# Transposed probabilities copied two heads at a time, one pair by ScalarE and one by VectorE

## The chip, the cores and the metric

The kernel runs on one core of one Trainium2 chip. The metric is the device time of one execution in microseconds (us); three runs of the kernel before took 2209.78, 2209.39 and 2207.82 us, median 2209.39.

## The reference

For each of 16 graphs of 512 nodes with 512 features there are two layers, each added to its input and layer-normalised. The first picks one of four expert matrices by a router, multiplies, and batch-normalises over the graphs that took the same expert. The second, in which the change lies, is attention with 16 heads of 32 features and the adjacency matrix as bias (it stands for both encodings, so it enters twice):

```python
q, k, v = (split_heads(x @ W.T) for W in (Wq, Wk, Wv))
a = jnp.einsum('bhnd,bhmd->bhnm', q, k) * scale + (adj + adj)[:, None]
a = jnp.where(row_nonzero, a, -jnp.inf)
p = jax.nn.softmax(a, axis=-1)
o = jnp.einsum('bhnm,bhmd->bhnd', p, v)
x = layernorm(x + o.reshape(B, N, D) @ Wo.T)
```

## The kernel before

The first layer takes the first 430 us of the span and is not touched. The attention stage runs the 16 graphs ("batches", b) one after the other. A batch has 16 steps (s): four groups of four heads (s // 4), and in each group the four tiles of 128 query rows (s % 4). A step handles the four heads of its group for one row tile. The order of the work is written out by hand for each engine, in program order; engines meet at semaphores only.

In step s TensorE issues the following, in this order. First come three of the four scores of step s+1 (`scores`, L630; each 128x512 in a PSUM bank of its own). Then the first half, six matmuls, of the one projection tile that the table SLOTS gives to this step (K, Q, V or output, L615). In the first step of a group the reciprocals of the row sums of the group before are spread by four transposes (`spread_recip`, L653); they write the first of the two banks in which transposed probabilities are collected. Then comes the fourth score of step s+1, which uses the bank of the first one and so waits until VectorE has taken the maximum of that (semaphore s_max). In even steps the product of the probabilities with V follows, for two row tiles at once (`weigh_v`, L645). Then the probabilities of heads 0 and 1 are transposed, each by four 128x128 transposes into one PSUM bank (`prob_transpose`, L661). In steps 5 to 8 the next batch's rows are transposed here (`y_rows`, L587), into a bank that must have been read by VectorE, and in steps 8 to 10 tiles of x (L595). The second half of the projection follows, and last heads 2 and 3 are transposed into the same two banks. In steps 8 and 9 (`late`) the whole projection comes after heads 2 and 3.

The two banks are t_bank[0] and t_bank[1]. Before, head j goes to bank j % 2, and each bank is copied to `probT` by an instruction of its own, on 128x512 elements. ScalarE copies heads 0 and 1 always, head 2 in all steps but 8 to 15 of the last batch, and head 3 in steps 1, 4, 5 and 6 (ACT_COPIES_3); VectorE copies the rest, at the start of the step that follows. TensorE waits for each bank apart: head 2 for the copy of head 0, head 3 for that of head 1, and in the next step head 0 for the copy of head 2 and head 1 for that of head 3 (`t_bank_freed`). Two counters, pT_act and pT_dve, carry this, and functions work out how far each has counted at a given step.

ScalarE in step s: the copy of the reciprocals in the first step of a group, a tile of x in steps 8 and 9, the copies of heads 0 and 1, the exponentials of heads 0 and 1 of step s+1 (L886), its copies of heads 2 and 3, the projection of this step, the exponentials of heads 2 and 3.

VectorE in step s: its copies of the step before (L1194), the bias and row maximum of three scores of step s+1 (`bias_and_max`, L1180), in steps that follow a K or Q projection the low half of it (`stage_low`, L959), the fourth maximum, and then what the layer norms, the residuals and the output of a group need (L1138, L1145, L1153, L1210, L1220). Steps 2 to 9 hold most of the latter.

In the first batch the four output projections are missing (steps 1, 2, 3, 5), and in the last one the eight projections of a next batch (steps 8 to 15).

Of the kernel before, what the change touches and what calls it, by code (L numbers as in the profile page):

```python
# [18 lines left out]
P = 128  # L19
# [3 lines left out]
F32 = mybir.dt.float32  # L23
# [36 lines left out]

ACT_COPIES_3 = (1, 4, 5, 6)


def act_copies(b, s):

    return [j for j in range(J) if j < 2 or (j == 2 and not dve_copies_2(b, s)) or (j == 3 and s in ACT_COPIES_3)]


def dve_copies_2(b, s):

    return b == B - 1 and s >= STEPS // 2


def copies_act(b, s, n=0):

    return sum(len(act_copies(step // STEPS, step % STEPS)) for step in range(b * STEPS + s)) + n


def copies_dve(b, s):

    return J * (b * STEPS + s) - copies_act(b, s)


def x1_tile(b, t):
# [9 lines left out]
def need(eng, sem, count):  # L94

    if not isinstance(count, int) or count > 0:
        eng.wait_ge(sem, count)
# [6 lines left out]
def gnn_program(nc, x, adj, adj_t, router_wt, router_b, expert_w, bn_gamma, bn_beta, WqT, WkT, WvT, WoT, out):  # L104
# [11 lines left out]
    with ExitStack() as ctx:  # L116
# [8 lines left out]

        bank = [ctx.enter_context(nc.psum_tensor(f"bank{i}", [P, 512], F32)) for i in range(8)]

# [161 lines left out]
        dense_bank = (bank[3], bank[7])  # L289
        t_bank, pv_bank = bank[4:6], bank[6]  # L290

        def by_block(ps):

            return ps[:, :].rearrange("p (h n) -> p h n", n=P)
# [228 lines left out]
        def _(pe):  # L523
# [109 lines left out]
            def weigh_v(b, s, par):  # L633

                g, t = s // NT, s % NT
                if s == 1:
                    pe.wait_ge(v_done, NT * b + NT)
                if t == 1:
                    need(pe, o_norm, G * b + g)
                pe.wait_ge(pT_act, copies_act(b, s + 1))  # L640
                pe.wait_ge(pT_dve, copies_dve(b, s + 1))
                for mt in range(NT):
                    for j in range(J):
                        c = (g * J + j) * HD
                        ins = mm(pv_bank[j * HD:(j + 1) * HD, (t - 1) * P:(t + 1) * P], v[:, par, mt, c:c + HD],  # L645
                                 probT[:, j, mt, :], start=(mt == 0), stop=(mt == NT - 1), skip_group_check=True)
                ins.then_inc(pv_ps, 1)

            def spread_recip(b, g):

                pe.wait_ge(wide_done, G * b + g + 1)
                for t in range(NT):
                    ins = nc.tensor.transpose(t_bank[0][:, t * P:(t + 1) * P],  # L653
                                              recip_wide[:, J * t:J * t + J, :].rearrange("p a d -> p (a d)"),
                                              ident[:, :])
                ins.then_inc(r_ps, 1)

            def prob_transpose(b, s, j):
                pe.wait_ge(exp_done, 64 * b + J * s + j + 1)
                for mt in range(NT):  # L660
                    ins = nc.tensor.transpose(t_bank[j % 2][:, mt * P:(mt + 1) * P],  # L661
                                              prob[:, s % 2, j, mt * P:(mt + 1) * P], ident[:, :])
                ins.then_inc(p_ps, 1)

            def t_bank_freed(n, b, s):

                if s > 0:
                    by_act = n + 2 in act_copies(b, s - 1)
                else:
                    by_act = n + 2 in act_copies(b - 1, STEPS - 1)  # L670
                if by_act:
                    need(pe, pT_act, copies_act(b, s))
                else:
                    need(pe, pT_dve, copies_dve(b, s) - (1 if n == 0 else 0))

# [18 lines left out]
            def batch(b, par, first, last):  # L694

                reader = [(freed[SLOTS[s][0]], NT * b + SLOTS[s][1] + 1) for s in (STEPS - 2, STEPS - 1)]
                for s in range(STEPS):
# [28 lines left out]
                    if group_end:  # L726
                        t_bank_freed(0, b, s)
                        spread_recip(b if s else b - 1, s // NT - 1 if s else G - 1)
# [8 lines left out]
                    if group_end:  # L737
                        pe.wait_ge(r_sb, G * b + s // NT)
                    if not group_end:
                        t_bank_freed(0, b, s)  # L740
                    prob_transpose(b, s, 0)
                    if late and s % 2 == 1:
                        next_scores((3,))
                    t_bank_freed(1, b, s)
                    prob_transpose(b, s, 1)
# [15 lines left out]
                    if last and s == STEPS - 1:  # L761
                        pe.wait_ge(s_max, 64 * B)
                        dense("o", b, 2, range(NT - 1), last_o_bank[2])
                    pe.wait_ge(pT_act, copies_act(b, s, 1))
                    prob_transpose(b, s, 2)
                    pe.wait_ge(pT_act, copies_act(b, s, 2))
                    prob_transpose(b, s, 3)
# [6 lines left out]
            iterations(batch)  # L774
            pe.wait_ge(pT_dve, copies_dve(B, 0) - 1)
            spread_recip(B - 1, G - 1)
# [7 lines left out]
        def _(act):  # L784
            def copy(dst, src, scale=1.0):
                return nc.scalar.activation(dst, src, ACT.Copy, scale=scale)  # L786
# [102 lines left out]

            def copy_probT(b, s, j):  # L890
                act.wait_ge(p_ps, 64 * b + J * s + j + 1)
                copy(probT[:, j, :, s % 2 * P:(s % 2 + 1) * P], by_block(t_bank[j % 2])).then_inc(pT_act, 1)

            def copy_recip(b, g):
                act.wait_ge(r_ps, G * b + g + 1)
                need(act, oT_lo, G * b + g)
                copy(recip[:, :], t_bank[0][:, :]).then_inc(r_sb, 1)

# [16 lines left out]
            def batch(b, par, first, last):  # L915
                for s in range(STEPS):
# [6 lines left out]
                    if s in XT_EARLY and not last:  # L923
                        xT_high(b + 1, XT_EARLY[s], xT_bank[XT_EARLY[s]])
                    copy_probT(b, s, 0)
                    copy_probT(b, s, 1)
                    if s in OT_STEPS and not (first and s == 0):
# [3 lines left out]
                    if ahead:  # L931
                        exp(nb, ns, 0)
                        exp(nb, ns, 1)
                    if 2 in act_copies(b, s):
                        copy_probT(b, s, 2)
                    if 3 in act_copies(b, s):
                        copy_probT(b, s, 3)
                    kind, i, rel = SLOTS[s]
# [15 lines left out]
        def _(dve):  # L954
# [236 lines left out]

            def copy_probT(b, s, j):
                dve.wait_ge(p_ps, 64 * b + J * s + j + 1)
                nc.vector.tensor_copy(probT[:, j, :, s % 2 * P:(s % 2 + 1) * P],  # L1194
                                      by_block(t_bank[j % 2])).then_inc(pT_dve, 1)

# [48 lines left out]
            def batch(b, par, first, last):  # L1245
                for s in range(STEPS):
# [3 lines left out]
                    gb, gg = (b, s // NT - 1) if s > 0 else (b - 1, G - 1)  # L1250
                    if s > 0 and dve_copies_2(b, s - 1):
                        copy_probT(b, s - 1, 2)
                    if s > 0 and s - 1 not in ACT_COPIES_3:
                        copy_probT(b, s - 1, 3)
                    elif s == 0 and not first:
                        copy_probT(b - 1, STEPS - 1, 3)
                    if ahead:
# [34 lines left out]
            iterations(batch)  # L1292
            copy_probT(B - 1, STEPS - 1, 2)
            copy_probT(B - 1, STEPS - 1, 3)
            weigh(B - 1, G - 1)
# [44 lines left out]
```

## Time and profile before

| | before |
|---|---|
| median of three runs | 2209.39 us |
| span of the profiled execution | 2207.8 us |
| TensorE busy (matmuls) | 2118.2 us, 96% |
| VectorE busy | 1585.9 us, 72% |
| ScalarE busy | 1565.0 us, 71% |
| copies of probabilities, ScalarE | 824, mean 594 ns |
| copies of probabilities, VectorE | 200, mean 685 ns |

The profile gives one execution. Its page has no time of that execution beside the span; the span runs from the first to the last instruction and is 1.6 us below the median of the runs. Busy time of an engine counts its instructions, not its waits; matmuls are pipelined, so one matmul is longer than the distance to the next. In a timeline each row has the start in us from the span's start, the duration, the engine, the line, the operation, what it writes and reads, and how many like it were merged into the row; in brackets stands how long the engine was idle before it and what ended that. "bank" stands for every PSUM bank.

### The profile page before, as it was taken

How to read it: one execution, taken by the hardware profiler on the slowest of the kernel's cores; microseconds unless marked ns; L12 is line 12 of the kernel's file. 1: busy time of each engine (PE TensorE's matmuls, PEld its weight loads, DVE VectorE, ACT ScalarE, POOL GpSimd, SP SyncE). 2: the span in 40 equal slices, each digit the busy share in tenths (PEclk: the TensorE clock that was granted, in tenths of full speed). 3: DMA queues.
4: the chain of work that ended last, by engine and by line, in shares of the span. 5: the costliest groups of instructions: out<-in, count | busy, mean ns of one | idle time of the engine just before them, and what ended most of it. 6: DMA issues, size and time to landing. Idle time of an engine off the chain costs nothing.

```text
span 2207.8 us, 42446 instructions
## 1 busy us (share of the span) xinstructions
PE 2118.2 (96%) x14627; PEld 1686.4 (76%) x14627; DVE 1585.9 (72%) x4020; ACT 1565.0 (71%) x3501; POOL 301.9 (14%) x659
## 2 busy tenths in 40 slices
PE   6999999689999999999999999999999999999996
PEld 5778887467777777777777777777777777777774
DVE  5887877366767676767676868686868686868675
ACT  3544443187878787878787878787878787878784
POOL 0000000110202020202020202020202020202011
PEclk9999999799999999999999999999999999999999
DMA  6444342687777777777777777777778777777761
GB/s 234 158 158 155 123 162 80 125 143 128 141 134 138 129 139 132 138 129 140 136 136 132 134 136 134 134 135 134 135 133 136 136 134 132 136 136 133 134 100 45
DMA packets 149008, 297.18 MB, mean 135 GB/s; under 512 B 14514, under 2 KB 14546, under 8 KB 148690
## 3 DMA queue, kind: packets, MB, share of 16 engines
q1 hardware_dynamic: 137490, 256.97, 62.1%
q0 software_dynamic: 11328, 37.76, 6.2%
q8 instruction: 110, 1.80, 0.4%
q14 instruction: 80, 0.66, 0.1%
HBM read 110.12 MB, written 50.33 MB: 73 GB/s over the span
## 4 chain that ended last, share of the span: by engine, by line
PE 68%; issue 14%; ACT 8%; DVE 7%; DMA 1%; POOL 0%; SPq 0%; DVEq 0%; ACTq 0%; POOLq 0%
PE bank L615 26%; PE bank L661 16%; PE bank L645 11%; PE bank L630 9%; ACT prob L886 4%; PE bank L535 2%; ACT probT L786 2%; DVE prob L1180 2%; PE bank L552 2%; DVE z L1145 1%; PE bank L653 1%; PE bank L587 1%; DVE st_ln L1138 1%; DMA qp<-stage_q 1%; ACT v L860 1%
## 5 line engine op out<-in xcount | busy, mean ns | idle before, releaser
L1180 DVE CUSTOM_DVE_ANT_0 prob<-bank,adj_sb 128x512 f32<-128x512 f32 x1024 | 657.8, 685 | 130.2 <-PE bank L630 128.4
L886 ACT ACTIVATE prob<-prob,neg_max 128x512 f32<-128x512 f32 x1024 | 731.6, 724 | 9.3 <-DVE neg_max L1189 5.4
L786 ACT ACTIVATE probT<-bank 128x512 f32<-128x512 f32 x824 | 455.3, 594 | 311.9 <-PE bank L661 309.5
L661 PE MATMUL bank<-ident,prob 128*128 128x128 f32 x4096 | 542.8, 275 | 9.8 <-ACT probT L786 9.7
L661 PEld LDWEIGHTS bank<-ident,prob 128*128 128x128 f32 x4096 | 465.5, 140 | 110.6 <-issue 45.3
L630 PE MATMUL bank<-kp,qp 128*128 128x512 f32 x1024 | 347.2, 420 | 9.0 <-DVE row_max L1180 8.0
L1194 DVE COPY probT<-bank 128x512 f32<-128x512 f32 x200 | 136.3, 685 | 231.7 <-PE bank L661 231.7
L645 PE MATMUL bank<-probT,v 128*32 128x256 f32 x4096 | 247.6, 382 | 7.6 <-DVE probT L1194 6.8
L630 PEld LDWEIGHTS bank<-kp,qp 128*128 128x128 f32 x1024 | 176.0, 190 | 41.3 <-DVE row_max L1180 18.7
L615 PE MATMUL bank<-xT,wkT 128*128 128x512 f32 x768 | 204.7, 403 | 1.5 <-DVE xT L959 1.5
L645 PEld LDWEIGHTS bank<-probT,v 128*32 128x32 f32 x4096 | 123.2, 109 | 108.0 <-issue 44.8
L886 ACT ACTIVATION_READ_ACCUMULATOR prob<-prob,neg_max 128x1 f32 x1024 | 204.9, 200 | 0.0
L615 PE MATMUL bank<-woT,oT 128*128 128x512 f32 x768 | 201.9, 399 | 0.0
L615 PE MATMUL bank<-xT,wqT 128*128 128x512 f32 x768 | 201.8, 398 | 0.0
L535 PE MATMUL bank<-adjT,x_part 128*128 128x512 f32 x768 | 183.6, 395 | 13.5 <-DVE adjT L972 13.5
L615 PE MATMUL bank<-wvT,xT 128*128 128x512 f32 x768 | 195.8, 398 | 0.0
L552 PE MATMUL bank<-zT,w_sel 128*128 128x512 f32 x768 | 180.5, 393 | 8.3 <-ACT outT L786 5.2
L535 PEld LDWEIGHTS bank<-adjT,x_part 128*128 128x128 f32 x768 | 144.3, 190 | 43.7 <-issue 13.4
L552 PEld LDWEIGHTS bank<-zT,w_sel 128*128 128x128 f32 x768 | 144.7, 189 | 41.7 <-ACT outT L786 7.3
L615 PEld LDWEIGHTS bank<-xT,wkT 128*128 128x128 f32 x768 | 141.9, 191 | 29.8 <-issue 1.9
L615 PEld LDWEIGHTS bank<-woT,oT 128*128 128x128 f32 x768 | 139.4, 188 | 27.9 <-issue 0.4
L615 PEld LDWEIGHTS bank<-wvT,xT 128*128 128x128 f32 x768 | 139.8, 188 | 27.0
(112 smaller groups left out, 2088.1 us busy)
## 6 DMA issues: line engine op xcount, KB each, us to landing
kp<-stage_k SPq DMA_DIRECT2D x256, 256.0 KB, 6.7
qp<-stage_q SPq DMA_DIRECT2D x256, 256.0 KB, 8.4
x_raw<-in_x_dram SPq DMA_DIRECT2D x16, 1024.0 KB, 7.5
adj_raw<-in_adj_t_dram SPq DMA_DIRECT2D x16, 1024.0 KB, 9.6
outT_spill<-outT SPq DMA_DIRECT2D x16, 1024.0 KB, 5.1
v<-outT_spill SPq DMA_DIRECT2D x16, 1024.0 KB, 15.3
z<-in_x_dram POOLq DMA_DIRECT2D x64, 256.0 KB, 4.5
adj_sb<-in_adj_dram SPq DMA_DIRECT2D x64, 256.0 KB, 8.1
```

The lines of the kernel that those rows point to most:

```text
L535: ins = mm(z_bank[i][:, :], x_part[a][:, mt, i * P:(i + 1) * P], adjT[c][:, mt, :], start=(mt == 0 and n == 0), stop=(mt == NT - 1 and n = ...
L552: ins = mm(ps[:, :], w_sel[a][:, ht, i * P:(i + 1) * P], zT[c][:, ht, :], start=(ht == 0 and n == 0), stop=(ht == NT - 1 and n == 2))
L587: ins = nc.tensor.transpose(ps[:, kt * P:(kt + 1) * P], v[:, par, kt, t * P:(t + 1) * P], ident[:, :])
L615: ins = mm(ps[:, :], w, m, start=(t == 0 and n == 0), stop=(t == NT - 1 and n == 2))
L630: mm(s_bank[j][:, :], qp[:, g % 2, j, t * P:(t + 1) * P], kp[:, g % 2, j, :], start=True, stop=True).then_inc(s_ps, 1)
L645: ins = mm(pv_bank[j * HD:(j + 1) * HD, (t - 1) * P:(t + 1) * P], v[:, par, mt, c:c + HD], probT[:, j, mt, :], start=(mt == 0), stop=(mt = ...
L653: ins = nc.tensor.transpose(t_bank[0][:, t * P:(t + 1) * P], recip_wide[:, J * t:J * t + J, :].rearrange("p a d -> p (a d)"), ident[:, :])
L661: ins = nc.tensor.transpose(t_bank[j % 2][:, mt * P:(mt + 1) * P], prob[:, s % 2, j, mt * P:(mt + 1) * P], ident[:, :])
L786: return nc.scalar.activation(dst, src, ACT.Copy, scale=scale)
L886: nc.scalar.activation(prob[:, s % 2, j, :], prob[:, s % 2, j, :], ACT.Exp, scale=2.0, bias=neg_max[:, s % 2, j:j + 1], accum_out=row_sum[ ...
L1180: nc.vector.tensor_tensor_reduce(prob[:, s % 2, j, :], s_bank[j][:, :], adj_sb[:, t, :], 1.0, LOWEST, ALU.add, ALU.max, row_max[:, g % 2, ...
L1194: nc.vector.tensor_copy(probT[:, j, :, s % 2 * P:(s % 2 + 1) * P], by_block(t_bank[j % 2])).then_inc(pT_dve, 1)
```

## The change

The two banks become one PSUM tensor of two banks, t_pair. Heads 0 and 1 are transposed into its halves and copied by one ScalarE instruction on 128x1024 elements; heads 2 and 3 go to the same halves and are copied by one VectorE instruction at the start of the next step (and at the end of the last). Each counter then counts one a step. TensorE waits for ScalarE's pair before head 2, for nothing before head 3, and for VectorE's pair before head 0 of the next step (in the first step of a group before the reciprocals). Head 1 waits for nothing of its own. In the diff empty lines are left out.

```diff
@@ -58,29 +58,6 @@
-ACT_COPIES_3 = (1, 4, 5, 6)
-def act_copies(b, s):
-    return [j for j in range(J) if j < 2 or (j == 2 and not dve_copies_2(b, s)) or (j == 3 and s in ACT_COPIES_3)]
-def dve_copies_2(b, s):
-    return b == B - 1 and s >= STEPS // 2
-def copies_act(b, s, n=0):
-    return sum(len(act_copies(step // STEPS, step % STEPS)) for step in range(b * STEPS + s)) + n
-def copies_dve(b, s):
-    return J * (b * STEPS + s) - copies_act(b, s)
 def x1_tile(b, t):
     return (NT * (2 * b - 2) + t) % (NT + 1)
@@ -123,7 +100,10 @@
         def sb(stack, name, shape, dt=F32):
             return stack.enter_context(nc.sbuf_tensor(name, shape, dt))
-        bank = [ctx.enter_context(nc.psum_tensor(f"bank{i}", [P, 512], F32)) for i in range(8)]
+        bank = [ctx.enter_context(nc.psum_tensor(f"bank{i}", [P, 512], F32)) for i in range(4)]
+        t_pair = ctx.enter_context(nc.psum_tensor("t_pair", [P, 2, 512], F32))
+        bank += [t_pair[:, half, :] for half in range(2)]
+        bank += [ctx.enter_context(nc.psum_tensor(f"bank{i}", [P, 512], F32)) for i in (6, 7)]
         ident = sb(ctx, "ident", [P, P])
@@ -287,7 +267,15 @@
         s_bank = (bank[0], bank[1], bank[2], bank[0])
         dense_bank = (bank[3], bank[7])
-        t_bank, pv_bank = bank[4:6], bank[6]
+        pv_bank = bank[6]
+        def pair_blocks():
+            return t_pair[:, :, :].rearrange("p j (m n) -> p (j m) n", n=P)
+        def probT_pair(j, s):
+            return probT[:, j:j + 2, :, s % 2 * P:(s % 2 + 1) * P].rearrange("p j m n -> p (j m) n")
         def by_block(ps):
@@ -637,8 +625,8 @@
                     pe.wait_ge(v_done, NT * b + NT)
                 if t == 1:
                     need(pe, o_norm, G * b + g)
-                pe.wait_ge(pT_act, copies_act(b, s + 1))
-                pe.wait_ge(pT_dve, copies_dve(b, s + 1))
+                pe.wait_ge(pT_act, STEPS * b + s + 1)
+                pe.wait_ge(pT_dve, STEPS * b + s + 1)
                 for mt in range(NT):
                     for j in range(J):
                         c = (g * J + j) * HD
@@ -650,7 +638,7 @@
                 pe.wait_ge(wide_done, G * b + g + 1)
                 for t in range(NT):
-                    ins = nc.tensor.transpose(t_bank[0][:, t * P:(t + 1) * P],
+                    ins = nc.tensor.transpose(t_pair[:, 0, t * P:(t + 1) * P],
                                               recip_wide[:, J * t:J * t + J, :].rearrange("p a d -> p (a d)"),
                                               ident[:, :])
                 ins.then_inc(r_ps, 1)
@@ -658,20 +646,13 @@
             def prob_transpose(b, s, j):
                 pe.wait_ge(exp_done, 64 * b + J * s + j + 1)
                 for mt in range(NT):
-                    ins = nc.tensor.transpose(t_bank[j % 2][:, mt * P:(mt + 1) * P],
+                    ins = nc.tensor.transpose(t_pair[:, j % 2, mt * P:(mt + 1) * P],
                                               prob[:, s % 2, j, mt * P:(mt + 1) * P], ident[:, :])
                 ins.then_inc(p_ps, 1)
-            def t_bank_freed(n, b, s):
-                if s > 0:
-                    by_act = n + 2 in act_copies(b, s - 1)
-                else:
-                    by_act = n + 2 in act_copies(b - 1, STEPS - 1)
-                if by_act:
-                    need(pe, pT_act, copies_act(b, s))
-                else:
-                    need(pe, pT_dve, copies_dve(b, s) - (1 if n == 0 else 0))
+            def t_pair_freed(b, s):
+                need(pe, pT_dve, STEPS * b + s)
             pe.wait_ge(w_lo, 4)
             for t in range(NT):
@@ -724,7 +705,7 @@
                     if last and s == STEPS - 1:
                         dense("o", b, 1, range(NT - 1), last_o_bank[1])
                     if group_end:
-                        t_bank_freed(0, b, s)
+                        t_pair_freed(b, s)
                         spread_recip(b if s else b - 1, s // NT - 1 if s else G - 1)
                     if not late:
                         next_scores((3,))
@@ -736,12 +717,11 @@
                         next_scores((3,))
                     if group_end:
                         pe.wait_ge(r_sb, G * b + s // NT)
-                    if not group_end:
-                        t_bank_freed(0, b, s)
+                    else:
+                        t_pair_freed(b, s)
                     prob_transpose(b, s, 0)
                     if late and s % 2 == 1:
                         next_scores((3,))
-                    t_bank_freed(1, b, s)
                     prob_transpose(b, s, 1)
                     if s in Y_STEPS and not last:
                         pe.wait_ge(*reader[other])
@@ -761,9 +741,8 @@
                     if last and s == STEPS - 1:
                         pe.wait_ge(s_max, 64 * B)
                         dense("o", b, 2, range(NT - 1), last_o_bank[2])
-                    pe.wait_ge(pT_act, copies_act(b, s, 1))
+                    pe.wait_ge(pT_act, STEPS * b + s + 1)
                     prob_transpose(b, s, 2)
-                    pe.wait_ge(pT_act, copies_act(b, s, 2))
                     prob_transpose(b, s, 3)
                     if late:
                         dense_half(0)
@@ -772,7 +751,7 @@
                         reader[s % 2] = (freed[kind], NT * (b + rel) + i + 1)
             iterations(batch)
-            pe.wait_ge(pT_dve, copies_dve(B, 0) - 1)
+            pe.wait_ge(pT_dve, STEPS * B)
             spread_recip(B - 1, G - 1)
             weigh_v(B - 1, STEPS - 1, 1)
             dense("o", B - 1, 3, range(NT - 1), last_o_bank[3])
@@ -887,14 +866,14 @@
                                      bias=neg_max[:, s % 2, j:j + 1],
                                      accum_out=row_sum[:, g % 2, J * t + j:J * t + j + 1]).then_inc(exp_done, 1)
-            def copy_probT(b, s, j):
-                act.wait_ge(p_ps, 64 * b + J * s + j + 1)
-                copy(probT[:, j, :, s % 2 * P:(s % 2 + 1) * P], by_block(t_bank[j % 2])).then_inc(pT_act, 1)
+            def copy_first_pair(b, s):
+                act.wait_ge(p_ps, 64 * b + J * s + 2)
+                copy(probT_pair(0, s), pair_blocks()).then_inc(pT_act, 1)
             def copy_recip(b, g):
                 act.wait_ge(r_ps, G * b + g + 1)
                 need(act, oT_lo, G * b + g)
-                copy(recip[:, :], t_bank[0][:, :]).then_inc(r_sb, 1)
+                copy(recip[:, :], t_pair[:, 0, :]).then_inc(r_sb, 1)
             def oT_high(b, g):
                 act.wait_ge(o_norm, G * b + g + 1)
@@ -922,8 +901,7 @@
                         copy_recip(gb, gg)
                     if s in XT_EARLY and not last:
                         xT_high(b + 1, XT_EARLY[s], xT_bank[XT_EARLY[s]])
-                    copy_probT(b, s, 0)
-                    copy_probT(b, s, 1)
+                    copy_first_pair(b, s)
                     if s in OT_STEPS and not (first and s == 0):
                         oT_high(b if s else b - 1, OT_STEPS[s])
                     if s in XT_MIDDLE and not last:
@@ -931,10 +909,6 @@
                     if ahead:
                         exp(nb, ns, 0)
                         exp(nb, ns, 1)
-                    if 2 in act_copies(b, s):
-                        copy_probT(b, s, 2)
-                    if 3 in act_copies(b, s):
-                        copy_probT(b, s, 3)
                     kind, i, rel = SLOTS[s]
                     if kind != "o" and is_live(s, first, last):
                         dense_out(kind, i, dense_bank[s % 2], b + rel, 1 - par)
@@ -1189,10 +1163,9 @@
                 nc.vector.tensor_scalar(neg_max[:, s % 2, :], row_max[:, g % 2, J * t:J * t + J], -2.0, None,
                                         ALU.mult).then_inc(neg_done, 1)
-            def copy_probT(b, s, j):
-                dve.wait_ge(p_ps, 64 * b + J * s + j + 1)
-                nc.vector.tensor_copy(probT[:, j, :, s % 2 * P:(s % 2 + 1) * P],
-                                      by_block(t_bank[j % 2])).then_inc(pT_dve, 1)
+            def copy_second_pair(b, s):
+                dve.wait_ge(p_ps, 64 * b + J * s + J)
+                nc.vector.tensor_copy(probT_pair(2, s), pair_blocks()).then_inc(pT_dve, 1)
             def inverse_sum(b, g):
@@ -1248,12 +1221,10 @@
                     ahead = not (last and ns == 0)
                     group_end = s % NT == 0 and not (first and s == 0)
                     gb, gg = (b, s // NT - 1) if s > 0 else (b - 1, G - 1)
-                    if s > 0 and dve_copies_2(b, s - 1):
-                        copy_probT(b, s - 1, 2)
-                    if s > 0 and s - 1 not in ACT_COPIES_3:
-                        copy_probT(b, s - 1, 3)
-                    elif s == 0 and not first:
-                        copy_probT(b - 1, STEPS - 1, 3)
+                    if s > 0:
+                        copy_second_pair(b, s - 1)
+                    elif not first:
+                        copy_second_pair(b - 1, STEPS - 1)
                     if ahead:
                         bias_and_max(nb, ns, (0, 1, 2))
@@ -1290,8 +1261,7 @@
                         xT_low(b + 1, XT_MIDDLE[s], xT_bank[XT_MIDDLE[s]])
             iterations(batch)
-            copy_probT(B - 1, STEPS - 1, 2)
-            copy_probT(B - 1, STEPS - 1, 3)
+            copy_second_pair(B - 1, STEPS - 1)
             weigh(B - 1, G - 1)
             oT_low(B - 1, G - 1)
             for t in range(NT):
```

## Rows read from the trace of the kernel before

**Rows 1.** The page's busy line: us, share of the span, instructions.

```profile
PE 2118.2 (96%) x14627; PEld 1686.4 (76%) x14627; DVE 1585.9 (72%) x4020; ACT 1565.0 (71%) x3501; POOL 301.9 (14%) x659
```

**Rows 2.** The page's chain that ended last, by engine.

```profile
PE 68%; issue 14%; ACT 8%; DVE 7%; DMA 1%; POOL 0%; SPq 0%; DVEq 0%; ACTq 0%; POOLq 0%
```

**Rows 3.** Busy time of each engine in one stretch, clock, DMA share, GB/s.

```profile
970.00:1080.00 110.00, 108.71 (x816) 86.58 (x815) 79.40 (x217) 86.92 (x208) 18.41 (x40) 1.00 0.76 134
```

**Rows 4.** Groups by line and shape: busy us, mean ns, idle before.

```profile
L786 ACT ACTIVATE probT<-bank 128x512 f32<-128x512 f32 x824 | 455.3, 594 | 311.9 <-PE bank L661 309.5
...
L1194 DVE COPY probT<-bank 128x512 f32<-128x512 f32 x200 | 136.3, 685 | 231.7 <-PE bank L661 231.7
...
L977 DVE TENSOR_TENSOR x_part<-x_raw,x_part 128x2048 fp32r<-128x2048 f32 x16 | 36.6, 2290 | 19.5 <-ACT x_part L786 19.5
...
L786 ACT ACTIVATE x_part<-x_raw 128x2048 fp32r<-128x2048 f32 x16 | 30.5, 1907 | 4.8 <-DMA x_raw<-in_x_dram 4.8
```

**Rows 5.** Timeline of TensorE in a step 3.

```profile
1008.03 0.94 PE L630 MATMUL bank<-kp,qp 128*128 128x512 f32 x3
...
1010.17 0.39 PE L630 MATMUL bank<-kp,qp 128*128 128x512 f32 x1
1010.40 1.03 PE L661 MATMUL bank<-ident,prob 128*128 128x128 f32 x8
...
1012.65 1.03 PE L661 MATMUL bank<-ident,prob 128*128 128x128 f32 x8
```

**Rows 6.** Timeline of VectorE, the same step.

```profile
1008.31 0.69 DVE L1194 COPY probT<-bank 128x512 f32<-128x512 f32 x1 [2.70 <-PE bank L661]
1008.92 0.68 DVE L1180 CUSTOM_DVE_ANT_0 prob<-bank,adj_sb 128x512 f32<-128x512 f32 x1
```

**Rows 7.** Timeline of all engines, the step 4 after it.

```profile
1013.44 0.94 PE L630 MATMUL bank<-kp,qp 128*128 128x512 f32 x3
...
1013.98 0.68 DVE L1194 COPY probT<-bank 128x512 f32<-128x512 f32 x1
...
1015.95 0.47 PE L630 MATMUL bank<-kp,qp 128*128 128x512 f32 x1
```

**Rows 8.** Timelines of TensorE, VectorE, steps 7 and 8 of that batch.

```profile
1035.62 0.94 PE L630 MATMUL bank<-kp,qp 128*128 128x512 f32 x3
1036.27 0.69 DVE L1180 CUSTOM_DVE_ANT_0 prob<-bank,adj_sb 128x512 f32<-128x512 f32 x1 [0.93 <-PE bank L630]
...
1038.86 0.65 PE L587 MATMUL bank<-ident,v 128*128 128x128 f32 x4
...
1041.52 0.94 PE L630 MATMUL bank<-kp,qp 128*128 128x512 f32 x3
...
1042.74 0.60 PE L653 MATMUL bank<-ident,recip_wide 128*128 128x128 f32 x4
...
1043.01 0.66 DVE L1194 COPY probT<-bank 128x512 f32<-128x512 f32 x1
...
1043.82 1.93 PE L645 MATMUL bank<-probT,v 128*32 128x256 f32 x32 [0.48 <-DVE probT L1194]
...
1046.02 1.03 PE L661 MATMUL bank<-ident,prob 128*128 128x128 f32 x8
...
1047.33 1.12 PE L661 MATMUL bank<-ident,prob 128*128 128x128 f32 x8
```

**Rows 9.** Timeline of ScalarE and TensorE, step 9 of that batch.

```profile
1053.64 1.08 ACT L786 ACTIVATE probT<-bank 128x512 f32<-128x512 f32 x2
...
1054.28 1.14 PE L661 MATMUL bank<-ident,prob 128*128 128x128 f32 x8 [0.40 <-ACT probT L786]
```

**Rows 10.** Timeline of TensorE, steps 10 and 11 of the last batch.

```profile
2153.68 0.50 PE L630 MATMUL bank<-kp,qp 128*128 128x512 f32 x1 [0.81 <-DVE row_max L1180]
...
2155.98 1.09 PE L661 MATMUL bank<-ident,prob 128*128 128x128 f32 x8
2157.32 1.14 PE L661 MATMUL bank<-ident,prob 128*128 128x128 f32 x8 [0.25 <-ACT probT L786]
```

## The prediction

> **What bounds the kernel now.** I read the page's busy line first: TensorE 96% of the span, VectorE 72%, ScalarE 71% [rows 1]. The chain that ended last runs 68% over TensorE, 8% over ScalarE and 7% over VectorE [rows 2]. One stretch of 110 us, about one batch of the attention stage, then shows TensorE at 108.71 us with the granted clock at 1.00 (2.4 GHz), VectorE at 79.40, ScalarE at 86.92 [rows 3]. So TensorE sets the pace, and only 1.29 us of 110 can be won: over the stage of 16 such batches at most 20 us. What matters is therefore whether the change makes TensorE wait, and that is read step by step in the timelines. A step begins where TensorE starts the three scores of the next step; I call that moment P and count from it.
>
> **Price of the new copies.** No copy of 128x1024 stands in the trace. ScalarE: 594 ns for 512, 1907 for 2048 (the latter out of SBUF) [rows 4]: 0.855 ns an element, so 1024 cost 0.594 + 0.438 = 1.03 us. Bounds: 0.95 (half of the 2048 copy) and 1.08 (two old copies in a row [rows 9]). VectorE: 685 ns and 2290 ns [rows 4]: 1.045 ns an element, so 1.22 us; bounds 1.15 and, for two copies in a row, 0.61 + 0.69 = 1.30, since a following instruction of 0.69 starts 0.61 after the one before [rows 6]. So behind the pair copy the next VectorE instruction starts after 1.22 - 0.075 = 1.145. I take the two middle values, as each lies between two rows of the same engine.
>
> In busy time ScalarE gives back 824 x 0.594 = 489 us less 256 x 1.03 = 264, and VectorE takes 256 x 1.22 = 312 where it had 200 x 0.685 = 137. ScalarE's gain is worth nothing, as it stands beside TensorE; VectorE's 175 us are hidden only where it has slack. The path is hit in two other ways: a pair copy starts only when both heads are transposed, and TensorE may write neither bank until the whole pair is copied.
>
> The Trainium skill (VectorE: DVE Perf Modes, section on the TRN2 errata, a fixed extra latency per instruction) says that one large instruction pays its fixed cost once and many small ones each time, which speaks for this change. The rows agree about the saving, 0.05 to 0.08 us a pair; that it lies on the path they don't show (rival 3). By the page's row for a copy out of PSUM, 120 cycles and one an element at 0.96 GHz, I estimate 1.19 us for the VectorE pair; the ordinary steps below would then mostly escape and the sum would be near 2276.
>
> **Ordinary steps.** VectorE's copy starts at P + 0.28 (1008.31 against 1008.03 [rows 5, 6]). The maximum of the first score then starts at 0.28 + 1.145 = 1.43 and ends at 2.11. TensorE waits for it before the fourth score, as both use one bank. A waiting engine starts some 0.05 late: first copy 1053.64 + 0.59, transposes 1054.28 [rows 9]. So the gate opens at 2.16, and the fourth score stood at 1010.17 - 1008.03 = 2.14 [rows 5]. A held matmul also shows its weight load: 0.50 against 0.39 us [rows 10, 5], 0.11. Loss 0.02 + 0.11 = 0.13.
>
> Heads 2, 3 wait for ScalarE's pair. Heads 0, 1 are transposed by 1010.40 + 1.03 = 1011.43; with 0.05, the copy of 1.03 and 0.05 the gate opens at 1012.56; they stood at 1012.65 [rows 5], behind half a projection. Margin 0.09 against a load of 0.11: loss 0.02. Steps 1, 2, 3, 5, 6, 7, 11, 13, 14, 15 pay the first term; 0 to 4 and 11 to 15 the second: 1.3 + 0.2 = **1.5 us a batch**. Both lie at the edge of their cover, so the true sum is between 0 and (both copies at their upper bounds) 3.0.
>
> **Step 4.** VectorE ends step 3 late. Its first maximum in step 3 stood at 1008.92, P + 0.89 [rows 6]; it moves to 1.43, and the copy that opens step 4 moves with it by 0.54, from 1013.98, P + 0.54 [rows 7], to 0.93 after a P that is itself 0.15 later. Maximum done: 0.93 + 1.145 + 0.685 + 0.05 = 2.81. The fourth score stood at 1015.95 - 1013.44 = 2.51: 0.30 + 0.11 = **0.41**.
>
> **Steps 7 and 8.** Here the old kernel gave VectorE nothing to copy in step 7 (both later copies of step 6 were ScalarE's), and its maximum started at 1036.27, P + 0.65 [rows 8]; now 1.43. The transposes of the batch's next rows wait for the low half of K, VectorE's instruction after three maxima: 1.43 + 3 x 0.61 + 0.685 + 0.05 = 4.00. They stood at 1038.86, 3.24: 0.76, of which 0.13 is counted, so **0.63**. VectorE's rest moves by 0.78 and step 8 starts 0.76 later, so its copy still starts at about 1043.01 - 1041.52 + 0.02 = 1.51 of step 8, but lasts to 2.73. The transposes of the reciprocals (1042.74, 1.22) write one of the pair's banks and now wait until 2.78; with their 0.60 the product with V starts at 3.38 or so instead of 1043.82, 2.30: **1.08**. Then heads 0, 1, at 1046.02 + 1.03, P + 5.53, end at 6.61; the pair is copied at 6.61 + 0.05 + 1.03 + 0.05 = 7.74. Heads 2, 3 stood at 1047.33, 5.81, and behind the 1.08 at 6.89: this step has no projection between the pairs, only four small transposes. 0.85 + 0.11 = **0.96**. What is queued behind them is the whole projection of the step, so nothing takes this back.
>
> **Step 9.** Heads 2, 3 already waited for the first of two copies, 0.40 us [rows 9]; now they wait for the pair: 1.03 - 0.59 = 0.44 more, less the 0.11 by which the second four waited (1.14 instead of 1.03): **0.33**. Steps 10 and 12 lose nothing further: step 10 follows a projection and step 12 has the reciprocals before its fourth score.
>
> **Sum.** 1.5 + 0.41 + 0.63 + 1.08 + 0.96 + 0.33 = 4.91 us a batch, 14 inner batches: 69 us. The first batch lacks the projection in steps 1, 2, 3, 5, the last in 8 to 14: 11 bare steps. There heads 2, 3 started 2157.32 - 2155.98 = 1.34 after heads 0, 1 [rows 10]; now 1.03 + 0.05 + 1.03 + 0.05 = 2.16, less 0.11: 0.71. VectorE, which in the last batch copies heads 2 and 3 one by one, starts when head 3, not head 2, is there: eight transposes less four, 1.03 - 0.60 [rows 8] = 0.43 more. 11 x 1.1 = 12 us. The remaining steps of these batches add 4.3 (4.91 less four ordinary ones) and 1.9 (0.41 + 0.63 and the small terms of steps 0 to 7). 69 + 12 + 6 = 87 us. The profiled span is 2207.8; the median of the runs is 2209.39, 1.6 more. 2209.4 + 87 = **2296 us**, 4% slower.
>
> Smaller edits: two waits fewer a step on TensorE's queue, cost nothing either way (its rows leave no idle between the steps); step 5 may lose 0.1 a batch as step 7 does, or win as much since ScalarE is early there; I leave it at nothing. No DMA moves by itself; the transfers of K and Q follow stage copies by 0.8 us and have a group of four steps to land.
>
> **Rivals.**
> 1. VectorE doesn't catch up by step 10: every microsecond added to it in steps 2 to 9 shows. Eight copies of 1.145 there, less four of 0.61: 6.7 us a batch, with 0.9 of the other steps 7.6, by 15 and 18 for the edges: 132 us, 2342. For it: steps 7 and 8 are VectorE's longest. Against it: VectorE has 110 - 79.40 = 30 us free a batch.
> 2. Little shows: the ordinary steps keep their margins and TensorE makes up in step 8 what VectorE is late, as a weight load slips in. Then step 9, half of step 8 and the bare steps remain: 1.3 x 14 + 12 = 30, 2240; with all hidden 2209. Against it is that TensorE has no idle time to give.
> 3. Faster: the fixed cost saved and ScalarE's 225 us matter, as TensorE's idle time is in truth caused by ScalarE. It would decide if the copies came back sooner than now, by at most the 20 us of idle: 2190. Against it: TensorE waits 0.40 for ScalarE in step 9 alone of the rows shown, and there the pair comes later.
>
> That the copies aren't merged as said I give no chance; the access patterns are plain.
>
> **Chances.** Forecast 0.70 (own range 2255 to 2330, from ordinary steps at 0 and half a term of step 8 to both copies at their upper bounds), rival 1 0.10, rival 2 0.14, rival 3 0.06. Range 2235 to 2340. A measurement of this kernel tells some 0.2%, 4 us, from no change: faster 0.06, same 0.06 (the hidden end of rival 2), slower 0.88.
>
> **What would show it.** In the profile after: copies of 128x1024 at 1.03 and 1.22 us; in step 8 transposes of the reciprocals held by VectorE's copy, and heads 2, 3 by ScalarE's, each about 1 us; in step 7 the row transposes held by the low half of K; fourth scores of 0.50 in ordinary steps; TensorE's busy share near 95% of a longer batch, ScalarE's near 62%. Wrong: VectorE's copy under 1.15, or idle time of TensorE below 3 us a batch.

## The result and the profile after

The changed kernel takes 2293.31 us (four runs, 2292.67 to 2295.66), the kernel before on the same chip 2209.59: ratio 1.038, 95% interval 1.0365 to 1.0394. It is slower by 84 us where 87 were forecast (2296). The page after, its busy line and its chain of what ended last:

```profile
PE 2153.2 (94%) x14627; PEld 1676.4 (73%) x14627; DVE 1751.2 (76%) x4076; ACT 1405.1 (61%) x2933; POOL 301.6 (13%) x659
...
PE 72%; issue 14%; DVE 8%; ACT 4%; DMA 1%; POOL 0%; SPq 0%; DVEq 0%; ACTq 0%; POOLq 0%
```

Against [rows 1, 2]: VectorE is busy for 165 us more, ScalarE for 160 less (175 and 225 were forecast; the 489 us of old ScalarE copies were count times mean, while [rows 4] has 455.3 busy, as copies in a row overlap), and on the chain ScalarE has become less while VectorE has become more. TensorE issues the same 14627 matmuls. One stretch of about one batch (now 115 us long) and the two copies:

```profile
660.00:775.00 115.00, 111.11 (x820) 86.01 (x816) 90.26 (x220) 77.18 (x172) 18.25 (x40) 1.00 0.74 129
```

```profile
L765 ACT ACTIVATE probT<-t_pair 128x1024 f32<-128x1024 f32 x256 | 262.5, 1025 | 486.9 <-PE t_pair L649 486.9
L1168 DVE COPY probT<-t_pair 128x1024 f32<-128x1024 f32 x256 | 312.3, 1220 | 246.2 <-PE t_pair L649 246.2
```

The clock is granted in full as in [rows 3]; TensorE is now idle for 3.9 us of 115, where it was for 1.3 of 110. The copies cost 1.025 and 1.220 us, as the two slopes of [rows 4] gave (1.03 and 1.22). The Trainium skill's row for a copy out of PSUM (VectorE: DVE Perf Modes, The TRN2 errata) gave an estimate of 1.19; the shortest of the 256 took 1.19, the median 1.22, so here the slope of this kernel's rows decides. The Trainium skill's sentence on large instructions (same page and section) is about sources in SBUF; for these copies out of PSUM the saving a pair is 0.05 us on ScalarE (1.08 for two in a row, 1.025 for the pair) and 0.07 on VectorE (1.29 for two in a row in E2 below, 1.220 for the pair).

Who held TensorE (first its matmuls, PE, then its weight loads, PEld; us in total, times, longest):

```profile
PE t_pair L649 <- ACT probT L765: 32.6, 39, 1.1
PE t_pair L641 <- DVE probT L1168: 22.4, 18, 1.4
...
PE bank L575 <- DVE stage_k L933: 6.8, 15, 0.5
PE bank L575 <- DVE stage_q L933: 6.7, 15, 0.5
```

```profile
PEld t_pair L649 <- ACT probT L765: 61.0, 159, 1.4
PEld bank L618 <- DVE row_max L1154: 59.2, 163, 1.7
```

The same two waits in the kernel before, where VectorE's maximum held 26 weight loads:

```profile
PE bank L661 <- ACT probT L786: 9.7, 24, 1.1
...
PEld bank L630 <- DVE row_max L1180: 18.7, 26, 1.6
```

L649 are the transposes of the probabilities, L641 those of the reciprocals, L575 those of the next batch's rows, L618 the scores. The weight loads are the ones to learn from: they waited 163 times for VectorE's maximum, yet PE shows only 10 such waits, as the matmuls before still ran; at 1065.48 below the load waited 0.29 and its matmul shows no idle time. What was lost there stands mostly in the longer matmul (0.50 instead of 0.39), not in a gap.

Steps 7 and 8 of an inner batch, as [rows 8] showed them before, in a timeline of all engines (start, us):

```profile
1063.31 0.94 PE L618 MATMUL bank<-kp,qp 128*128 128x512 f32 x3
1063.59 1.23 DVE L1168 COPY probT<-t_pair 128x1024 f32<-128x1024 f32 x1 [0.55 <-PE t_pair L649]
...
1064.73 0.68 DVE L1154 CUSTOM_DVE_ANT_0 prob<-bank,adj_sb 128x512 f32<-128x512 f32 x1
...
1065.48 0.19 PEld L618 LDWEIGHTS bank<-kp,qp 128*128 128x128 f32 x1 [0.29 <-DVE row_max L1154]
1065.48 0.50 PE L618 MATMUL bank<-kp,qp 128*128 128x512 f32 x1
...
1067.31 0.66 PE L575 MATMUL bank<-ident,v 128*128 128x128 f32 x4 [0.45 <-DVE stage_k L933]
...
1069.98 0.94 PE L618 MATMUL bank<-kp,qp 128*128 128x512 f32 x3
...
1071.47 1.19 DVE L1168 COPY probT<-t_pair 128x1024 f32<-128x1024 f32 x1
...
1072.72 0.66 PE L641 MATMUL t_pair<-ident,recip_wide 128*128 128x128 f32 x4 [1.36 <-DVE probT L1168]
...
1073.30 1.93 PE L633 MATMUL bank<-probT,v 128*32 128x256 f32 x32
...
1076.37 0.60 PE L575 MATMUL bank<-ident,v 128*128 128x128 f32 x4
1076.57 1.02 ACT L765 ACTIVATE probT<-t_pair 128x1024 f32<-128x1024 f32 x1 [2.08 <-PE t_pair L649]
...
1077.65 1.09 PE L649 MATMUL t_pair<-ident,prob 128*128 128x128 f32 x8 [0.68 <-ACT probT L765]
```

Counted from the step's start: step 7's first maximum at 1.42 (forecast 1.43), the row transposes at 4.00 (4.00); step 8's VectorE copy at 1.49 (1.51), the reciprocals at 2.74 (2.78), the product with V at 3.32 (3.38), heads 2 and 3 at 7.67 (7.74).

### The profile page after: what moved, and what is told of

Its sections match the earlier page's. It is cut to its first block, busy times and chain, and to the rows that moved or that the text cites. A ratio compares the mean times of both kernels' runs of the same rounds, so it can differ in the third digit from the quotient of the medians.

```text
span 2291.1 us, 41423 instructions
## 1 busy us (share of the span) xinstructions
PE 2153.2 (94%) x14627; PEld 1676.4 (73%) x14627; DVE 1751.2 (76%) x4076; ACT 1405.1 (61%) x2933; POOL 301.6 (13%) x659
## 4 chain that ended last, share of the span: by engine, by line
PE 72%; issue 14%; DVE 8%; ACT 4%; DMA 1%; POOL 0%; SPq 0%; DVEq 0%; ACTq 0%; POOLq 0%
PE bank L603 28%; PE t_pair L649 18%; PE bank L633 10%; PE bank L618 9%; DVE prob L1154 2%; PE bank L523 2%; ACT probT L765 2%; PE t_pair L540 2%; PE t_pair L641 2%; DVE probT L1168 1%; ACT prob L865 1%; PE bank L575 1%; DVE z L1119 1%; DVE st_ln L1112 1%; DMA qp<-stage_q 1%
## 5 line engine op out<-in xcount | busy, mean ns | idle before, releaser
L649 PE MATMUL t_pair<-ident,prob 128*128 128x128 f32 x4096 | 543.0, 275 | 33.2 <-ACT probT L765 32.6
L765 ACT ACTIVATE probT<-t_pair 128x1024 f32<-128x1024 f32 x256 | 262.5, 1025 | 486.9 <-PE t_pair L649 486.9
L649 PEld LDWEIGHTS t_pair<-ident,prob 128*128 128x128 f32 x4096 | 464.6, 141 | 131.6 <-ACT probT L765 61.0
L1168 DVE COPY probT<-t_pair 128x1024 f32<-128x1024 f32 x256 | 312.3, 1220 | 246.2 <-PE t_pair L649 246.2
L618 PE MATMUL bank<-kp,qp 128*128 128x512 f32 x1024 | 365.0, 438 | 12.9 <-DVE row_max L1154 12.2
L618 PEld LDWEIGHTS bank<-kp,qp 128*128 128x128 f32 x1024 | 176.5, 190 | 81.8 <-DVE row_max L1154 59.2
L865 ACT ACTIVATION_READ_ACCUMULATOR prob<-prob,neg_max 128x1 f32 x1024 | 195.2, 191 | 0.0
L540 PE MATMUL t_pair<-zT,w_sel 128*128 128x512 f32 x768 | 180.3, 393 | 8.3 <-ACT outT L765 5.2
L540 PEld LDWEIGHTS t_pair<-zT,w_sel 128*128 128x128 f32 x768 | 144.7, 189 | 41.6 <-ACT outT L765 7.3
L603 PEld LDWEIGHTS bank<-xT,wqT 128*128 128x128 f32 x768 | 139.6, 188 | 28.0
```

The costliest lines, as they stand in the source:

```text
L540: ins = mm(ps[:, :], w_sel[a][:, ht, i * P:(i + 1) * P], zT[c][:, ht, :], start=(ht == 0 and n == 0), stop=(ht == NT - 1 and n == 2))
L603: ins = mm(ps[:, :], w, m, start=(t == 0 and n == 0), stop=(t == NT - 1 and n == 2))
L618: mm(s_bank[j][:, :], qp[:, g % 2, j, t * P:(t + 1) * P], kp[:, g % 2, j, :], start=True, stop=True).then_inc(s_ps, 1)
L649: ins = nc.tensor.transpose(t_pair[:, j % 2, mt * P:(mt + 1) * P], prob[:, s % 2, j, mt * P:(mt + 1) * P], ident[:, :])
L865: nc.scalar.activation(prob[:, s % 2, j, :], prob[:, s % 2, j, :], ACT.Exp, scale=2.0, bias=neg_max[:, s % 2, j:j + 1], accum_out=row_sum[ ...
L1168: nc.vector.tensor_copy(probT_pair(2, s), pair_blocks()).then_inc(pT_dve, 1)
```

## Experiments

For each kernel a table of step lengths, worked out from TensorE's timeline: the distance between the rows in which the three scores start, in us, median over 10 to 14 inner batches. It is the reading on which most of what follows rests.

| step | before | after | E1 | E2 | E3 | E4 |
|---|---|---|---|---|---|---|
| 1, 3, 11, 13, 15 (mean) | 5.42 | 5.56 | 5.56 | 5.42 | 5.43 | 5.56 |
| 2 | 7.43 | 7.57 | 7.57 | 7.43 | 7.44 | 7.58 |
| 4 | 7.89 | 8.22 | 8.22 | 8.04 | 7.90 | 8.21 |
| 5 | 6.41 | 6.66 | 6.67 | 6.29 | 6.79 | 6.74 |
| 6 | 7.88 | 8.02 | 8.01 | 7.88 | 7.88 | 7.88 |
| 7 | 5.90 | 6.67 | 6.66 | 6.29 | 5.90 | 5.90 |
| 8 | 9.52 | 11.38 | 10.55 | 10.11 | 10.36 | 10.00 |
| 9 | 6.96 | 7.36 | 6.95 | 6.97 | 7.36 | 7.36 |
| 14 | 7.45 | 7.58 | 7.58 | 7.43 | 7.98 | 7.58 |
| all 16 | 110.11 | 114.83 | 113.55 | 111.11 | 112.39 | 112.63 |

Steps 0, 10 and 12 move by 0.02 at most in every column. Step 14 varies from batch to batch in two kernels, before (7.43 to 7.77) and E3 (7.44 to 8.54). The theory: the loss lies in waits for whole pairs at fixed points of the step order. Rivals: VectorE's extra 165 us of work set the time; or merging saves a fixed cost and ScalarE's part is a gain.

**E1: the changed kernel, ScalarE with two copies again.**

```diff
-                    pe.wait_ge(pT_act, STEPS * b + s + 1)
+                    pe.wait_ge(pT_act, 2 * (STEPS * b + s) + 1)
                     prob_transpose(b, s, 2)
+                    pe.wait_ge(pT_act, 2 * (STEPS * b + s) + 2)
                     prob_transpose(b, s, 3)
...
-                    copy_first_pair(b, s)
+                    copy_probT(b, s, 0)
+                    copy_probT(b, s, 1)
```

> The changed kernel with one part undone: ScalarE copies heads 0 and 1 again by two instructions, and heads 2 and 3 wait for one bank each; VectorE keeps its pair. Theory (the loss sits in the waits for whole pairs, at fixed points of the step order): what ScalarE's pair costs goes away, that is 0.84 us in step 8 and 0.37 in step 9 of 15 batches and 0.71 in each of 11 bare steps, 26 us: 2267 us. Ordinary steps keep their 0.13, step 7 its 0.77. Rival (VectorE's 175 us more of work set the time): nothing changes for VectorE, so 2290 or more. Rival (one instruction saves its fixed cost): two copies are dearer, 2293 to 2300.

Measured 2263.75 us, 1.0234 of the kernel before (1.0217 to 1.0252). Against the changed kernel step 8 is shorter by 0.83 and step 9 by 0.41; no other step moves. Step 8 in TensorE's timeline:

```profile
607.80 0.66 PE L641 MATMUL t_pair<-ident,recip_wide 128*128 128x128 f32 x4 [1.36 <-DVE probT L1170]
...
611.46 0.60 PE L575 MATMUL bank<-ident,v 128*128 128x128 f32 x4
611.90 1.12 PE L649 MATMUL t_pair<-ident,prob 128*128 128x128 f32 x8
```

VectorE's hold of 1.36 is there as in the changed kernel; heads 2 and 3 follow the row transposes without a wait. So the two holds of step 8 are separate, and ScalarE's pair costs 1.038 - 1.0234 of the time before, 32 us of the 84.

**E2: the kernel before, the division of the work alone.** Single copies, each bank freed by itself, but heads 2 and 3 always by VectorE.

```diff
-ACT_COPIES_3 = (1, 4, 5, 6)
+ACT_COPIES_3 = ()
...
 def dve_copies_2(b, s):
-    return b == B - 1 and s >= STEPS // 2
+    return True
...
                     elif s == 0 and not first:
+                        copy_probT(b - 1, STEPS - 1, 2)
                         copy_probT(b - 1, STEPS - 1, 3)
```

> The kernel before with the division of the work alone: heads 0 and 1 by ScalarE, heads 2 and 3 by VectorE in every step, but every head with its own copy and its own bank released by itself. Theory: VectorE's two copies start as soon as head 2 is there, so the first maximum is done 0.35 us earlier than behind the pair and ordinary steps lose nothing; step 7 loses 0.4, step 8 0.65, four bare steps of the first batch 0.4 each: 18 us, 2228 us. Rival (VectorE's work sets the time): VectorE does even more than in the changed kernel, 512 x 0.685 = 351 us of copies against 312, so 2293 or more.

Measured 2228.72 us, 1.008 (1.0063 to 1.0097). VectorE copies for longer than in the changed kernel (328 us busy against 312) and yet 66 us of the 84 are gone, so its work as such doesn't set the time. The ordinary steps are back at their old lengths, although two copies keep VectorE longer than one pair: their 0.14 came from a copy that starts with head 3 instead of head 2. In a step 3 of E2 the two copies start 0.16 us before the step and the first maximum stands at 1.05; in the changed kernel the pair starts at 0.28 and the maximum stands at 1.43. Left are steps 4 (0.15), 7 (0.39) and 8 (0.59), while step 5 even gains 0.12 (ScalarE, with fewer copies, activates the next batch's rows at 1.86 of the step instead of 2.79); in step 8 the reciprocals wait for one bank:

```profile
1050.48 0.66 PE L653 MATMUL bank<-ident,recip_wide 128*128 128x128 f32 x4 [0.83 <-DVE probT L1194]
```

That is 0.83, not 1.36.

**E3: the kernel before, ScalarE's pair alone.** Heads 2 and 3 stay as they were.

```diff
                     pe.wait_ge(pT_act, copies_act(b, s, 1))
                     prob_transpose(b, s, 2)
-                    pe.wait_ge(pT_act, copies_act(b, s, 2))
                     prob_transpose(b, s, 3)
...
-                    copy_probT(b, s, 0)
-                    copy_probT(b, s, 1)
+                    copy_first_pair(b, s)
```

> The kernel before with ScalarE's pair alone: heads 0 and 1 copied by one instruction, heads 2 and 3 as before by single copies in the old division. Theory: the same 26 us as are lost when this part is undone in the changed kernel: 0.84 in step 8, 0.37 in step 9, 0.71 in 11 bare steps: 2236 us. Rival (fixed cost saved, ScalarE is what idles TensorE): 2195 to 2209.

Measured 2248.31 us, 1.0166 (1.0149 to 1.0183): 12 us more than expected, and no gain from the saved fixed cost. Steps 8 and 9 lose 0.84 and 0.40 as foreseen. Two steps were not foreseen. In step 5 (0.38) the row transposes wait for ScalarE's activation of those rows. It starts 3.19 us after the step's start instead of 2.79, as step 4's single copies of heads 2 and 3 ahead of it start at 0.35 instead of -0.05, behind that step's pair:

```profile
583.91 1.07 ACT L788 ACTIVATE probT<-t_pair 128x512 f32<-128x512 f32 x2
...
586.75 0.81 ACT L862 ACTIVATE v<-v,bn_bias,bn_scale 128x512 f32<-128x512 f32 x1
...
587.71 0.63 PE L590 MATMUL bank<-ident,v 128*128 128x128 f32 x4 [0.71 <-ACT v L862]
```

In step 14 (0.53) the scores that open the next step wait for a time that the trace puts to no releaser, 0.41 us in this batch:

```profile
644.95 2.63 SPq L389 DMA_DIRECT2D qp<-stage_q  x4
...
656.49 0.92 PE L633 MATMUL bank<-kp,qp 128*128 128x512 f32 x3 [0.41 <-issue]
```

These are the first scores of the next batch, and the program lets them wait for the transfers of its K and Q. The last of the four transfers of Q was issued at 647.0 and landed 9.4 us later, at 656.4. In 14 of the 15 batches that have a successor the scores start within some 0.1 us of that landing; in the other the landing came 0.3 us ahead of them and the step took 7.44. ScalarE, behind its pair and its single copies, stages Q 0.4 us later in step 13 than before (1.35 against 0.95 after its start), so the transfers start later. In the kernel before, step 14 is longer (7.57 to 7.77) in just five batches, and in these the scores start within some 0.1 us of the landing too. In the changed kernel the landing comes some 0.2 us or more ahead of them in every batch, so there this wait costs nothing. So parts of this change don't add up exactly: ScalarE's pair costs 32 us beside VectorE's pairs and 37 in the old division.

**E4: the changed kernel, ScalarE copies the second pair of steps 4 to 7.**

```diff
+ACT_SECOND = (4, 5, 6, 7)
...
+                    if s in ACT_SECOND:
+                        act_second_pair(b, s)
...
-                    if s > 0:
+                    if s > 0 and s - 1 not in ACT_SECOND:
                         copy_second_pair(b, s - 1)
```

> The changed kernel with the second pair of steps 4 to 7 copied by ScalarE, still as one instruction, so that VectorE opens steps 5 to 8 without a copy. Theory: steps 5, 6 and 7 take what they took before, step 8 no longer holds the reciprocals for VectorE and its product with V starts earlier than even before, at about 1.8 us after the step's start (2.30 before, 3.32 in the changed kernel); left are the ordinary 0.13 to 0.15 in seven steps, 0.3 in step 4, 0.84 less 0.5 in step 8, 0.37 in step 9: 2.0 us a batch and the edges, 2255 us. Rival (ScalarE is the next bound): its copy of 1.03 us holds heads 0 and 1 of the next step, 2280 or more.

Measured 2259.16 us, 1.0215 (1.0198 to 1.0232). Steps 6 and 7 are back at 7.88 and 5.90 and the product with V in step 8 starts 1.95 us after the step's start (expected 1.8). Step 5 is the miss: 6.74 instead of 6.41, its row transposes now wait for ScalarE's activation (0.7 a batch, as in E3). ScalarE's idle time (39% in the changed kernel) is worth something only where its list of work has a gap before a deadline.

**Three kernels from the one before.** In E4 step 8 showed what a free VectorE is worth at that point, and the waits of step 5 and 9 were there before the change already. So: V1 lets ScalarE copy head 3 of step 7 too; V2 adds the fourth activation in step 3 instead of 4; V3 adds, in step 9, ScalarE's tile of x after the copies of heads 0 and 1. The edits of V1 and, behind the dots, what V2 adds (V3's isn't shown):

```diff
-ACT_COPIES_3 = (1, 4, 5, 6)
+ACT_COPIES_3 = (1, 4, 5, 6, 7)
...
-RELU_STEPS = {2: (0,), 3: (1, 2), 4: (3,)}
+RELU_STEPS = {2: (0,), 3: (1, 2, 3)}
```

> The kernel before with one more copy moved: ScalarE copies head 3 in step 7 too, so that VectorE opens step 8 without a copy. If the hold of VectorE's copy in step 8 is a price of its own (0.48 us there in the kernel before), step 8 falls from 9.52 to about 9.05 and nothing else moves: 7 us, 2203 us. Rival (ScalarE's 0.5 us more delays the reciprocals or the exponentials by as much): no change.

> As the last, and the fourth activation of the next batch's rows moves from step 4 to step 3 on ScalarE, since in step 5 their transposes wait for it (0.34 to 0.5 us). Expected: step 5 falls from 6.41 to about 6.0, 5 us more: 2198 us. Rival (the reciprocals' copy in step 4 then comes 0.8 us later and holds heads 0 and 1): as the last or slower.

> As the last, and in step 9 ScalarE copies heads 0 and 1 before the tile of x instead of after it. In the kernel before heads 2 and 3 wait 0.40 us there for the first copy. Expected: step 9 falls from 6.96 to about 6.55, 6 us more: 2192 us. Rival (the tile of x, later by 1 us, holds VectorE and through it the next step): as the last.

V1: 2202.65 us, 0.9964 (0.9951 to 0.9978); step 8 falls from 9.52 to 8.98. V2: **2196.17 us, 0.9939** (0.9925 to 0.9952); step 5 falls from 6.41 to 5.90. The waits of the row transposes after V1 and after V2 (the 14.9 us are one wait ahead of the first batch):

```profile
PE bank L587 <- ACT v L860: 20.6, 16, 14.9
```

```profile
PE bank L587 <- ACT v L860: 14.9, 1, 14.9
```

V3 missed: 2201.91 us, step 9 rose from 6.97 to 7.35. The wait for ScalarE's copies went, but the step's projection now waits for the tile of x that was put behind them:

```profile
PE bank L615 <- DVE xT L961: 11.2, 16, 1.5
...
PE bank L661 <- ACT probT L786: 4.4, 9, 1.8
```

The rival in its expectation had the tile of x as the new hold, but of VectorE; it is TensorE's projection that waits, for VectorE's low half of that tile. V2 is the fastest of all that was run, 0.6% below the kernel before.

## Why the prediction was right, and which of its terms were off

- *Price of the copies*: both within 1% of the values taken.
- *Ordinary steps*: the first term, 0.13 for the fourth score, was measured as 0.12 to 0.15, with the matmul of 0.50 as forecast. The second, 0.02 for heads 2 and 3, isn't there: steps 0 and 12, which would pay it alone, move by 0.01. The margin of 0.09 held.
- *Step 4* was mis-sized: 0.33 against 0.43 (the 0.41 of the step and 0.02 of the ordinary ones). The maximum came as worked out (the fourth score at 1043.23 - 1040.42 = 2.81), but the 0.11 for its weight load was counted although the old row already had it: 0.47 in [rows 7], where an ordinary one has 0.39.
- *Step 5* was left at the ordinary 0.13 and lost 0.25: its row transposes wait for the low half of Q just as step 7's do for that of K (0.46 of idle before them), which the prediction named and put at nothing.
- *Step 7*: 0.77 against 0.76. E4, in which VectorE has no copy there, brings it back to 5.90, so the cause is shown.
- *Step 8*: 1.86 against 2.04. The product with V lost 1.02 (1.08 forecast), heads 2 and 3 0.84 (0.96): the 0.11 for their weight load was again one too many, since the old eight took 1.12 [rows 8] and the new ones 1.09. E1 takes away the second hold alone; E4 moves the product with V to 1.95 and shows that the first one is VectorE's lateness.
- *Step 9*: 0.40 against 0.33, by E1 wholly ScalarE's pair.
- *Sum*: 114.83 - 110.11 = 4.72 us a batch against 4.91. Times 14 that is 66 of the 83 us by which the profiled span grew; the first and last batch hold the remaining 17 (18 forecast). That this part came out so near is luck: the single bare steps lost from 0.54 (step 3 of the first batch) to 2.01 (step 11 of the last) where 1.1 was put on each, and the 0.43 in it for a second VectorE copy was counted in the first batch too, where ScalarE copied head 2. In a bare step heads 2 and 3 start 2.21 us after heads 0 and 1 (2232.70 and 2234.91 in TensorE's timeline; 2.16 forecast, 1.34 in [rows 10]).
- *Transfers*: "a group of four steps to land" doesn't hold for the first Q of the next batch, which is projected in step 12 and needed at the start of step 15. It cost nothing in the changed kernel, but 0.14 to 0.34 us in five batches of the one before and up to 1.1 in E3.

Rival 1 (VectorE never catches up) fell: step 10 has its old length, and E2 is faster with more VectorE work. Rival 2 fell with the ordinary steps, which lost 0.14, and with step 8, which lost 1.86: TensorE made nothing up. Rival 3 fell with the result and with E3. The errors of single terms, from -0.18 to +0.12 a batch, partly cancelled; that the total is nearer than its parts is luck.

By parts, from the ratios, the 84 us are: the division of the work 18 (E2 against before), VectorE's pair 34 (E1 against E2), ScalarE's pair 32 (after against E1), each to within some 4 us by the intervals.

## What to carry to other kernels

Here merging two evictions (copies out of PSUM) into one instruction saved some 0.05 to 0.07 us of an engine, and cost the wait for the second input before it starts and for the end of the whole copy before either bank is free; where the engine that fills the banks is the bound, count the cover between fill and refill at each place of the schedule. A mean over all steps hides this: here 4 of 16 steps carried 3.4 of 4.7 us. The idle share of an engine that is off the path says little either: look for the instruction with a deadline behind its new work.

## What the runs showed of the hardware that was not expected

In step 11, one of the bare steps of the last batch, TensorE's granted clock fell, which it did not in the kernel before at the same place. Three stretches of 8 us from the changed kernel, and eight transposes in the third of them:

```profile
2222.00:2230.00 8.00, 5.13 (x31) 3.68 (x31) 5.90 (x13) 7.27 (x18) 0.00 (x0) 1.00 1.07 173
2230.00:2238.00 8.00, 5.25 (x53) 3.37 (x53) 4.32 (x13) 4.14 (x11) 0.24 (x2) 1.00 0.26 94
2238.00:2246.00 8.00, 6.71 (x49) 4.83 (x53) 5.79 (x18) 4.43 (x10) 1.49 (x4) 0.79 0.00 0
```

```profile
2240.41 1.97 PE L649 MATMUL t_pair<-ident,prob 128*128 128x128 f32 x8 [1.11 <-ACT probT L765]
```

Where 1.00 is 2.4 GHz, a mean of 0.79 says that part of the third stretch ran at 1.2 GHz; from 2240 to 2242 us the granted clock was 0.50. In the two stretches ahead of it TensorE was busy for 5.1 and 5.3 of 8 us. The eight transposes took 1.97 us instead of 1.09 and the three scores behind them 1.49 instead of 0.94. Step 11 lost 2.01 us where its neighbours 10 and 12 lost 1.22 and 1.32, so the clock cost some 0.7 to 0.8 of the 84 us here, by estimate from these steps. In the corresponding steps before, TensorE was busy for 6.0 to 7.2 of 8 us and the clock stayed at 1.00.

The same happened once more, in steps 5 and 6 of the first batch, of which step 5 is a bare one: the granted clock was 0.63 from 478 to 480 us and 0.51 from 480 to 482, and eight transposes took 1.91 us; the kernel before has 1.00 there. The prediction had no term for the clock.
